# Attention product in two stacked streams, and convolved features turned by VectorE in 32x32 blocks

**Profile.** How to read it: one execution, slowest core, us unless ns; L and a number is a source line. 1 busy time by engine, 2 the same in 40 slices (tenths; PEclk the granted TensorE clock), 3 DMA queues, 4 the chain that set the end, 5 groups by cost and what they waited for, 6 DMA issues and landing times.

```text
span 387.9 us, 6193 instructions
## 1 busy us (share of the span) xinstructions
PE 363.5 (94%) x2200; PEld 321.0 (83%) x2200; DVE 280.8 (72%) x495; ACT 149.6 (39%) x277; POOL 160.5 (41%) x140
## 2 busy tenths in 40 slices
PE   3999789897999999999999999999999996899996
PEld 2689678786898998989898998889898985797795
DVE  2858998876687948985788848994589747785343
ACT  4645754461325422642336321551244413431200
POOL 4486755875346305660447215730246025410000
PEclk9999999998999999999999999999999998999999
DMA  8838104010322112410340022110341003202101
GB/s 277 308 95 294 29 20 144 2 27 3 108 84 82 29 53 82 135 27 0 108 143 28 18 84 92 41 27 0 125 148 21 8 29 108 81 2 81 54 29 54
DMA packets 22642, 29.87 MB, mean 77 GB/s; under 512 B 2400, under 2 KB 12768, under 8 KB 22624
## 3 DMA queue, kind: packets, MB, share of 16 engines
q1 hardware_dynamic: 21872, 28.18, 22.5%
q10 hardware_dynamic: 752, 1.45, 1.1%
HBM read 19.13 MB, written 8.39 MB: 71 GB/s over the span
## 4 chain that ended last, share of the span: by engine, by line
PE 70%; DVE 2%; DMA 2%; ACT 1%; issue 1%; POOL 0%; SPq 0%
PE rows L401 9%; PE feat L401 8%; PE rows L403 8%; PE rows L402 8%; PE feat L402 8%; PE feat L403 8%; PE score L401 4%; PE score L403 4%; PE score L402 4%; PE aux L401 2%; PE aux L402 2%; PE aux L403 2%; PE aux L541 1%; DMA swap<-x 1%; PE score L456 1%
## 5 line engine op out<-in xcount | busy, mean ns | idle before, releaser
L1008 POOL TENSOR_TENSOR soft<-soft,smx 128x512 f32<-128x512 f32 x32 | 33.7, 1052 | 49.7 <-DVE smx L1230 49.5
L995 POOL TENSOR_TENSOR vdiag<-tmp,keep 128x1024 fp32r<-128x1024 f32 x8 | 15.8, 1971 | 88.6 <-PE aux L403 88.5
L767 ACT ACTIVATE soft<-soft 128x512 f32<-128x512 f32 x32 | 20.1, 630 | 66.5 <-POOL soft L1008 66.3
L1019 POOL TENSOR_TENSOR soft<-soft,srec 128x512 f32<-128x512 f32 x32 | 35.7, 1119 | 14.5 <-DVE srec L1237 14.2
L401 PE MATMUL feat<-y,wd 128*128 128x256 f32 x128 | 36.7, 287 | 0.0
L401 PE MATMUL feat<-c,wq 128*128 128x256 f32 x128 | 36.6, 286 | 0.0
L402 PE MATMUL feat<-y,wd 128*128 128x256 f32 x128 | 36.2, 283 | 0.0
L403 PE MATMUL feat<-y,wd 128*128 128x256 f32 x128 | 36.2, 283 | 0.0
L403 PE MATMUL feat<-c,wq 128*128 128x256 f32 x128 | 36.2, 283 | 0.0
L402 PE MATMUL feat<-c,wq 128*128 128x256 f32 x128 | 36.1, 282 | 0.0
L724 ACT ACTIVATE probsT<-soft 128x512 fp32r<-128x512 f32 x32 | 19.9, 631 | 23.7 <-DVE soft L1248 23.6
(11 more groups left out here) (236 smaller groups left out, 1133.2 us busy)
## 6 DMA issues: line engine op xcount, KB each, us to landing
xin<-swap SPq DMA_DIRECT2D x16, 256.0 KB, 2.5
x<-in_x SPq DMA_DIRECT2D x14, 256.0 KB, 2.6
swap<-x SPq DMA_DIRECT2D x14, 256.0 KB, 2.4
out<-x SPq DMA_DIRECT2D x14, 256.0 KB, 2.0
staging<-in_x SPq DMA_DIRECT2D x6, 512.0 KB, 4.4
kdiag<-kv_hl SPq DMA_DIRECT2D x60, 32.0 KB, 2.0
wq_raw<-in_wq SPq DMA_DIRECT2D x2, 512.0 KB, 8.5
wo_raw<-in_wo SPq DMA_DIRECT2D x2, 512.0 KB, 10.7
```

Of the source, the lines that this page charges most:

```text
L767: act.activation(soft[:, p, :], soft[:, p, :], ACT.Exp).then_inc(s_exp, 1)
L995: pool.tensor_tensor(vdiag[:, 0:2 * GB * 4 * HD].rearrange("p (n c d) -> p n c d", c=4, d=HD), vnat.rearrange("p (n e) -> p n e", e=2 * HD ...
L1008: pool.tensor_tensor(s, s, smx[:, p, :].unsqueeze(2).to_broadcast((P, 2 * HC, SEQ)), ALU.subtract).then_inc(s_sub, 1)
L1019: pool.tensor_tensor(s, s, srec[:, p, :].unsqueeze(2).to_broadcast((P, 2 * HC, SEQ)), ALU.mult).then_inc(s_norm, 1)
```

**Old kernel.**

| | before |
|---|---|
| median of 3 runs | 390.12 us (387.92 to 391.19) |
| profiled execution, its own time | 389.7 us |
| its span in the profile | 387.9 us |
| PE busy | 363.5 us (94%), 2200 instructions |
| PEld busy | 321.0 us (83%) |
| DVE busy | 280.8 us (72%), 495 instructions |
| ACT busy | 149.6 us (39%), 277 instructions |
| POOL busy | 160.5 us (41%), 140 instructions |
| chain that ended last | PE 70%, DVE 2%, DMA 2%, ACT 1%, issue 1% |
| mean granted TensorE clock | 0.991 |

**Task.**

```python
# conditional 1x1 convolution: weights mixed per batch from 8 kernels
c1 = einsum('boi,bih->boh', agg_w, x) + agg_b[:, :, None]
# attention: 32 query heads of 16, one key and one value head; ALiBi bias, causal softmax
q = (c1 @ Wq).reshape(b, s, 32, 16)
k, v = split(c1 @ Wkv)
attn = softmax(where(causal, einsum('bqhd,bkd->bhqk', q, k) * scale + bias, -inf))
x = x + einsum('bhqk,bkd->bqhd', attn, v).reshape(b, s, 512) @ Wo
# grouped convolution over the features (9 taps), a per-batch context and a bias
y = conv(x, weight) + ctx[:, :, None] + bias[None, :, None]
# feed-forward: a base product and 8 experts of rank 64, weighted per batch
base = einsum('bsi,oi->bso', y, W_org)
coeffs = softmax((y.mean(axis=1) @ Wq2.T) @ keys.T / sqrt(128))
h = einsum('bsi,eir->bser', y, lora_down)
x = x + base + einsum('be,bser,ero->bso', coeffs, h, lora_up)
```

**Patch.** Three things at once. (1) The attention product takes V's HI and LO side by side as one stationary operand of 128 columns, so two matmuls (probabilities HI, LO) stand in the place of three; the HI and LO streams come out in the two halves of the PSUM partitions. ScalarE copies the LO half to SBUF, VectorE adds the HI half, ScalarE makes the HI of the sum and VectorE its LO. (2) TensorE's four 128x128 transposes of each half of the convolved features are gone; ScalarE adds the context to both halves (VectorE did it for the second before), and VectorE turns the tile in 32x32 blocks. The features then lie in another order on the partitions, so `wd` and `worg` are loaded in four blocks of 32 partitions each, and the expert weights are made in matching blocks. (3) In the passes after the first, the first query product of the next group stands ahead of the output projection and no longer between the second and third score products; orders on ScalarE and VectorE change with it.

```diff
-        vdiag = sb("vdiag", [P, (2 * GB + 1) * 4 * HD], F32R)
+        vdiag = sb("vdiag", [P, GB, 2, 4 * HD], F32R)
...
+            def load_by_block(name):
+
+                rows = w_d[name].rearrange("(c l) (r n) -> r l c n", l=SEQ, r=PH)
+                for r in range(PH):
+                    sp.dma_start(raw[name][SEQ * r:SEQ * (r + 1)], rows[r]).then_inc(w_in[name][0], 16)
...
-            load_weight("worg")
-            sp.wait_ge(zeroed, 3)
+            load_by_block("worg")
+            sp.wait_ge(zeroed, 2)
...
# PE: attend
-                    vs = [vdiag[:, (s * GB + n) * 4 * HD:(s * GB + n + 2) * 4 * HD] for s in (HI, LO)]
-                    ps = [probsT[:, s, n].rearrange("p a b -> p (a b)") for s in (HI, LO)]
-                    mm = split_mm(avbank[q][:, m // 2, m % 2 * GT:(m % 2 + 1) * GT],
-                                  vs[HI], vs[LO], ps[HI], ps[LO], True, True)
+                    v_both = vdiag[:, n].rearrange("p s n -> p (s n)")
+                    for s in (HI, LO):
+                        mm = pe.matmul(avbank[q][:, m // 2, m % 2 * GT:(m % 2 + 1) * GT], v_both,
+                                       probsT[:, s, n].rearrange("p a b -> p (a b)"), start=s == HI, stop=s == LO)
...
-            def transpose_y(b, q):
-                pe.wait_ge(y_t[q], b + 1)
-                for m in range(4):
-                    mm = pe.transpose(ytbank[q][:, m * P:(m + 1) * P], tmp[:, q, m * P:(m + 1) * P], kp("ident"))
-                mm.then_inc(yt_mm, 1)
...
# PE: front_and_back
                     kv(g + 1)
+                    queries(g + 1, 0)
                     pe.wait_ge(out_add, NQ * (b - 1) + 1)
                     out_proj(b, 0)
                     pe.wait_ge(out_add, NQ * b)
                     out_proj(b, 1)
                 scores(g, 0)
                 scores(g, 1)
-                queries(g + 1, 0)
+                if first:
+                    queries(g + 1, 0)
                 scores(g, 2)
                 scores(g, 3)
...
                 conv(b, 1)
-                transpose_y(b, 0)
                 queries(g + 1, 3)
-                transpose_y(b, 1)
...
# ACT
-            def o_split(b, q):
+            def o_copy_lo(b, q):
                 act.wait_ge(av_mm, NQ * b + q + 1)
                 for half in range(2):
-                    copy(o_part(b, HI, half, q), av_part(half, q)).then_inc(o_hi, 1)
+                    copy(o_sum_part(half, q), av_part(half, q, LO)).then_inc(o_copy, 1)
+
+            def o_split(b, q):
+                act.wait_ge(o_add, 2 * (NQ * b + q + 1))
+                copy(o_all(b, HI, q), o_sum(q)).then_inc(o_hi, 1)
...
+                o_copy_lo(b, 0)
+                o_copy_lo(b, 1)
                 o_split(b, 0)
                 o_split(b, 1)
...
-                y_context(b)
+                y_context(b, 0)
                 if more:
                     act.wait_ge(c1_mm, NQ * (g + 3))
                 probs_split(g, 0)
                 y_split(b, 0)
+                if more:
+                    c1_bias(g + 2, 0)
+                y_context(b, 1)
                 probs_split(g, 1)
                 y_split(b, 1)
                 if more:
-                    c1_bias(g + 2, 0)
                     c1_bias(g + 2, 1)
...
# DVE
+            def o_total(b, q, half):
+                dve.wait_ge(o_copy, 2 * (NQ * b + q) + half + 1)
+                dve.tensor_tensor(o_sum_part(half, q), av_part(half, q, HI), o_sum_part(half, q), add)\
+                   .then_inc(o_add, 1)
+
             def o_rest(b, q):
-                dve.wait_ge(o_hi, 2 * (NQ * b + q + 1))
-                for half in range(2):
-                    dve.tensor_tensor(o_part(b, LO, half, q), av_part(half, q),
-                                      o_part(b, HI, half, q).bitcast(F32), sub).then_inc(o_lo, 1)
+                dve.wait_ge(o_hi, NQ * b + q + 1)
+                dve.tensor_tensor(o_all(b, LO, q), o_sum(q), o_all(b, HI, q).bitcast(F32), sub).then_inc(o_lo, 1)
...
-            def y_context(b):
...
+            def y_transpose(b, q):
+                dve.wait_ge(y_t[q], b + 1)
+                dve.transpose(ytbank[q], tmp[:, q, :]).then_inc(y_tr, 1)
...
+                o_total(b, 0, 0)
+                o_total(b, 0, 1)
+                o_total(b, 1, 0)
                 o_rest(b, 0)
+                o_total(b, 1, 1)
                 o_rest(b, 1)
...
                 s_total(g, 2)
+                y_transpose(b, 0)
                 s_transpose(g, 1, False)
-                y_context(b)
+                s_total(g, 3)
                 y_rest(b, 0)
-                s_total(g, 3)
+                y_transpose(b, 1)
                 y_rest(b, 1)
```

More of the change, by code:

```diff
@@ L60 @@
 WEIGHTS = ["wq", "wo", "wd", "worg", "wu"]
+BY_BLOCK = ["wd", "worg"]
 MLP_N = START_AT["sel"][0]
@@ L133, in q_half, with av_part, o_sum, o_all @@
             return q_x[:, s, :].rearrange("p (b c s) -> p b c s", b=GB, c=PH)[:, :, 2 * k:2 * k + 2, :]
-        def av_part(half, q):
-            return avbank[q][0:64].rearrange("p a (b h s) -> p h s (a b)", b=2, h=HC)[:, 4 * half:4 * half + 4]
+        def av_part(half, q, s):
+            return avbank[q][64 * s:64 * s + 64].rearrange("p a (b h s) -> p h s (a b)", b=2, h=HC)[:, 4 * half:4 * half + 4]
+        def o_sum(q):
+            return soft[:, q, :].rearrange("p (h n) -> p h n", h=PH)
+        def o_all(b, s, q):
+            return o_of(b)[:, s, :, q * P:(q + 1) * P]
         def is_last(b):
@@ L180, in out_row, with o_sum_part @@
             return sc[q] if is_last(b) else row[q]
-        def o_part(b, s, half, q):
-            return o_of(b)[64 * half:64 * half + 64, s, :, q * P:(q + 1) * P].rearrange("p h (s b) -> p h s b", b=4)
+        def o_sum_part(half, q):
+            return o_sum(q)[64 * half:64 * half + 64].rearrange("p h (s b) -> p h s b", b=4)
         def c1_part(s, q):
@@ L244, in build @@
             sem("s_rec"), sem("s_norm"), sem("s_tr"), sem("p_hi"), sem("p_lo01"), sem("p_lo23"))
-        av_mm, o_hi, o_lo = sem("av_mm"), sem("o_hi"), sem("o_lo")
+        av_mm, o_copy, o_add, o_hi, o_lo = sem("av_mm"), sem("o_copy"), sem("o_add"), sem("o_hi"), sem("o_lo")
         wo_mm, x1_add = sem("wo_mm"), sem("x1_add")
         xph_hi, xph_lo = sem("xph_hi"), sem("xph_lo")
-        y_mm, y_t, yt_mm = sem("y_mm"), [sem(f"y_t{q}") for q in range(NQ)], sem("yt_mm")
+        y_mm, y_t, y_tr = sem("y_mm"), [sem(f"y_t{q}") for q in range(NQ)], sem("y_tr")
         y_sum, y_hi, y_lo = sem("y_sum"), sem("y_hi"), sem("y_lo")
@@ L341, in _ @@
                              kv_hl[src:src + HD, :, :].bitcast(F32)).then_inc(k_spread, 16)
-            load_weight("wd")
+            load_by_block("wd")
             for q in range(NQ):
@@ L427, in experts @@
                 for t in range(PH):
-                    mm = pe.matmul(aux[:, 0, t * EXPERTS:(t + 1) * EXPERTS], kp("wq2")[:, t * P:(t + 1) * P],
-                                   kp("keysT"), start=True, stop=True)
+                    for r in range(PH):
+                        at = r * P + t * SEQ
+                        mm = pe.matmul(aux[SEQ * r:SEQ * (r + 1), 0, t * EXPERTS:(t + 1) * EXPERTS],
+                                       kp("wq2")[:, at:at + SEQ], kp("keysT"), start=True, stop=True)
                 mm.then_inc(expert_mm, 1)
@@ L511, in attend @@
                     n = 4 * q + m
-                    vs = [vdiag[:, (s * GB + n) * 4 * HD:(s * GB + n + 2) * 4 * HD] for s in (HI, LO)]
-                    ps = [probsT[:, s, n].rearrange("p a b -> p (a b)") for s in (HI, LO)]
-                    mm = split_mm(avbank[q][:, m // 2, m % 2 * GT:(m % 2 + 1) * GT],
-                                  vs[HI], vs[LO], ps[HI], ps[LO], True, True)
+                    v_both = vdiag[:, n].rearrange("p s n -> p (s n)")
+                    for s in (HI, LO):
+                        mm = pe.matmul(avbank[q][:, m // 2, m % 2 * GT:(m % 2 + 1) * GT], v_both,
+                                       probsT[:, s, n].rearrange("p a b -> p (a b)"), start=s == HI, stop=s == LO)
                 mm.then_inc(av_mm, 1)
             def out_proj(b, q):
-                pe.wait_ge(o_hi, 2 * (NQ * b + q + 1))
-                pe.wait_ge(o_lo, 2 * (NQ * b + q + 1))
+                pe.wait_ge(o_hi, NQ * b + q + 1)
+                pe.wait_ge(o_lo, NQ * b + q + 1)
                 for c in range(PH):
@@ L593, in _ @@
             mix(1)
-            pe.wait_ge(zeroed, 3)
+            pe.wait_ge(zeroed, 2)
             pe.wait_ge(agg_done, 1)
@@ L707, in _ @@
             conv(g, 1)
[L708 to L711, removed]
+            lora_up(b, 1)
             base(g, 0)
@@ L730, in split_weight @@
             def split_weight(name, c):
-                act.wait_ge(w_in[name][c // 2], 16)
+                if name in BY_BLOCK:
+                    act.wait_ge(w_in[name][0], 16 * PH)
+                else:
+                    act.wait_ge(w_in[name][c // 2], 16)
```

(45 more changed lines are left out.)

**Estimate beforehand.** TensorE, busy 94% of the span, was taken to bound the kernel. Five loop passes lose 2.5 us, the first and last groups give back about 3.5 us: net 1 us faster, 389 us, range 381 to 396 us.

**Outcome.** Slower: a run takes 3.8% more time than it did.

The changed kernel takes 404.87 us (median of 4 runs, 404.46 to 406.1) against 390.65 us before: a ratio of 1.0385, with a 95% interval of 1.0348 to 1.0422, so about 15 us slower (the two medians are 14.2 us apart, the two profiled spans 15.0 us). The profiled execution has a span of 402.9 us against 387.9 us.

The account below looks back on a forecast made before the run.

Parts of the forecast that it names:

- What TensorE saves: On TensorE: 64 fewer attention products 7.7 us, sixteen transpose sets 5.8 us; at most 13.5 us, 1.7 us per group.
- The wait before the output projection: Copy, add, copy, subtraction take 4.1 us before the first output projection, TensorE's covering work 3.84 us: 0.3 us stall.
- The two stalls between the score products: With the query product moved away, the last two score products stall about 0.9 us together, behind the bias additions.
- The wait before the base product: TensorE comes 1.3 us earlier, VectorE's subtraction for the convolved features does not: a stall of about 1 us.
- the residual addition and so the swap come later: Part of the reason given for the about 1 us stall on the convolved features; no size of its own.
- The number of such passes: Five loop passes, each with 2.2 us new stalls against 1.7 us saved: 0.5 us worse, 2.5 us in all.
- The first and last groups: Outside the loop passes, other work covers the waits, so these groups give back about 3.5 us.
- The strongest way to the other side: VectorE queue and later swap lengthen every pass by 1.5 us, last groups gain nothing: 398 us; no chance of its own.

**Why the prediction was wrong.**

The forecast was 389 us, within 1% of before, in a range of 381 to 396 us. The measured time, 404.87 us, lies outside. The new waits were named; their size, above all at the end, was not.

**The main cause.** The attention output's extra copy on ScalarE and addition on VectorE stand in the path from the attention product to the residual addition and so to the swap through HBM. With the two streams and the query product's new place, but TensorE turning the features as before, the kernel took 398.04 us, 8.4 us over the kernel before (389.63 us). The same kernel without the copy and the addition took 387.56 us (390.16 us for the kernel before beside it). So the two steps cost about 10.5 us and turned a gain of 2.6 us into that loss; how much of it is their place in the chain and how much their load on the two engines, that run does not tell. The second cause is the turn of the features on VectorE: that alone, with the attention product as before, took 394.03 us, a loss of 4.4 us. The losses of the two halves sum to 12.8 of the 15 us; the rest came only with both.

**What TensorE saves** (forecast: at most 13.5 us, 7.7 for the attention products and 5.8 for the transposes). Right: per pass the attention products take 1.91 us instead of 2.87, and the transposes' 0.7 us are gone. But saved time of TensorE is worth nothing where it then waits.

**The wait before the output projection** (0.3 us forecast in each pass). It is 0.3 us from start to start, 0.20 us of it shown as idle time. **The two stalls between the score products** (0.9 us forecast, since the query product no longer fills them). From the first score product to the mixing product took 5.78 us before, with 1.44 us of query product in it, and 5.26 us after without it: 0.92 us. Right in size. But this trade was not the cause. With the query product back in its old place the kernel took 406.68 us, not less.

**The wait before the base product** (about 1 us forecast, with TensorE there 1.3 us earlier). The size was too small and its make-up wrong. It is 1.5 us: in one loop pass the base product could have started at about 215.97 us and starts at 217.46. But TensorE came only 0.1 us earlier, 24.9 instead of 25.0 us into the pass, because the waits ahead had taken 1.6 of the 1.7 us saved. The forecast had counted these waits and not taken them off. The whole 1.5 us is lateness of the features: VectorE's subtraction for `y` starts 25.6 instead of 24.1 us into the pass. A wait of 0.4 us before the convolution was missing from the sum. Together a pass has 0.3 + 0.9 + 0.4 + 1.5 = 3.1 us of new stalls against 1.7 us saved, which is the measured 1.4 us; the forecast had 2.2 us and so 0.5 us. The missing 0.9 us are in the chain that the forecast named but did not count out, "the residual addition and so the swap come later". The attention output is ready 1.4 us later in the pass, and the small cast for the mixing weights behind it took 1.00 us instead of 0.37. The swap is therefore written 1.9 us later, VectorE stands idle 1.32 us for the turned rows, and all that follows in its order is late. When the three VectorE instructions for the mixing weights were moved off that path, to the end of the pass ahead, the changed kernel took 399.40 us and passes 2 to 5 fell back to 42.9 us. The same move in the kernel before gave 389.26 us against 390.16, which is no change.

**The number of such passes** ("each of the five loop passes", 2.5 us in all). The loop has four passes, 2 to 5. They lost 6.5 us, 2.3 us of it in pass 2; with pass 6, written out behind the loop in nearly the same order, it is 7.4 us.

**The first and last groups** (forecast to give back 3.5 us, "with other work to cover waits"). This step failed, and it is the largest error. Up to the attention product of group 1 the changed kernel lost 1.6 us, and behind the loop 6.9 us: 0.9 us in pass 6, 2.6 us in pass 7 and 3.4 us from the last group's attention product on. Without pass 6, counted above, that is 7.6 us lost where 3.5 were to be won, 11 of the 16 us between forecast and result. At the end less work is left to fill TensorE, and what was added to the chain from attention to swap to features shows as its waits. In the last stretch these are 1.62 us before the output projection (none in the kernel before), 2.82 us before the convolution (two of 0.62 and 0.73 us) and 0.72 us before the base product (none before). With the copy and the addition left out, this end took 116.4 us, to the tenth what it took before the change. The features' turn alone made it 118.2 us, and at the start it made the first base product wait 2.50 us, where there had been no wait. The two halves alone account for 3.1 and 1.8 of the 6.9 us. In the changed kernel about 3 of the 6.9 us are TensorE at a lower clock, 1.6 us in one base product and 1.3 us in the last group's convolution, shown below; neither half alone has these two.

**The strongest way to the other side** ("the VectorE queue and later swap lengthen every pass by 1.5 us, and the last groups gain nothing", 398 us). Its mechanism is the one that the runs show, and passes 3 to 5 came out as it said, 1.4 us longer each; the ends were worse, and it fell 7 us short. The stated range ended at 396 us, below this case.

**On the turn itself.** The Trainium skill, "VectorE: DVE Perf Modes", section "The three transpose paths", says that VectorE's transpose works on 32x32 blocks that are turned each by itself, and its section "Rules for kernel authors" sends a 128x128 transpose to TensorE where the result may go to PSUM. The change lives with the blocks by loading the weights in a matching order; no run here makes a full 128x128 turn on VectorE. The traces show the price: a block turn of 128x512 took VectorE 0.69 to 0.73 us, on an engine with almost no idle time in that stretch, where TensorE's four transposes had taken 0.36 us.

**What to carry to other kernels.**

Work taken from the busiest engine is a gain only if what replaces it is not on the way to that engine's next operand: count the whole chain out, through the DMA at its far end, at the place where the other engines' queues have no gap. Price the last pass by itself, as there nothing covers a longer chain. If a chain must grow, first move out of its way what stands between it and the DMA that it feeds; here three small instructions were worth 5.5 of the 15 us, and nothing in the kernel before, where TensorE never waited for that chain in the loop.

**What the hardware showed beside this.**

**Small VectorE operations held by GpSimd.** The cast and the subtraction on 64 columns took 0.20 and 0.22 us when they were moved to a place where GpSimd was idle, but 1.00 and 1.24 us in the changed kernel, while GpSimd ran its own subtractions. The timeline of GpSimd in the changed kernel:

```profile
198.91 2.55 POOL L979 TENSOR_TENSOR probsT<-staging,probsT 128x512 fp32r<-128x512 f32 x2 [3.54 <-ACT probsT L730]
```

Its two instructions end at about 200.18 and 201.46 us; VectorE's cast ends at 200.25 and its subtraction at 201.53 us, each about 0.07 us behind one of them. In the kernel before, the same pair (GpSimd from 191.67 us on, also 2.55 us) ended in the same way:

```profile
192.65 0.37 DVE L1153 CAST mix_hl<-mix_a 128x64 fp32r<-128x64 f32 x1
193.05 1.25 DVE L1155 TENSOR_TENSOR mix_hl<-mix_a,mix_hl 128x64 fp32r<-128x64 f32 x1
```

So in these two cases the cast's time is set by where in GpSimd's instruction it begins, and of the 3.1 us that stood in front of the residual addition about 1.8 us were this. The Trainium skill, "SBUF — State Buffer", section "Who interferes with whom", calls the port pair that VectorE shares with GpSimd an exclusive lock: a cast in a mode that uses both pairs, or an operation with two SBUF inputs, can meet a GpSimd instruction there, and the one that comes second is blocked for the whole of the other. The trace agrees: the cast and the subtraction each end 0.07 us behind the end of a GpSimd instruction.

**The clock after waits.** In the last stretch but one TensorE waited 1.14, 3.13 and 2.52 us. Behind the last wait the base product began and its matmuls, 0.23 us apart elsewhere, soon came 0.43 us apart (TensorE's timeline after):

```profile
345.08 0.47 PE L416 MATMUL rows<-worg,y 128*128 128x512 f32 x1 [2.52 <-DVE y L1302]
...
345.73 0.63 PE L418 MATMUL rows<-worg,y 128*128 128x512 f32 x1
346.16 0.63 PE L416 MATMUL rows<-worg,y 128*128 128x512 f32 x1
```

The granted clock from 345.0 to 352.2 us was 0.76 of 2.4 GHz, a mix of its two levels, 1.2 and 2.4 GHz, and the base product took 7.15 us instead of 5.54. With the features' turn alone a wait of 2.54 us stood at the same place and the product took 5.54 us. In the last stretch it came again: behind a wait of 2.82 us the last group's convolution ran at a granted clock of 0.57 (373.1 to 376.7 us), and the starts of its first nine matmuls spread over 3.32 us, against 1.98 us in the kernel before. With the features turned by TensorE as before and the two attention streams kept, the wait there was 2.31 us and the clock stayed at 1.00. The changed kernel, then that one:

```profile
373.17 0.77 PE L416 MATMUL aux<-xphase,wconv 128*128 128x512 f32 x1 [2.82 <-DVE xphase L1235]
```
```profile
368.08 0.47 PE L416 MATMUL aux<-xphase,wconv 128*128 128x512 f32 x1 [2.31 <-DVE xphase L1237]
```

So nearly the same wait was paid once with the clock and once without; what decides that stays open.
